# Row gathers without a bounds check in a two-layer graph kernel

### Which function is being tuned?

```python
def L0(h, adj, w_self, w_neigh):                 # graph layer
    s = adj @ h[:, 0]                            # 0 where a row has no neighbour
    return relu(h @ w_self.T + s[:, None] * sum(w_neigh, axis=1)[None, :])

def L1(h, adj, W, a_l, a_r):                     # graph attention, 4 heads of 64
    mask = adj + eye > 0
    Wh = (h @ W).reshape(n, 4, 64)
    sl, sr = einsum(Wh, a_l), einsum(Wh, a_r)
    e = leaky_relu(sl[:, :, None] + sr.T[None], 0.2), -inf outside mask
    return elu(softmax(e) @ Wh)

x = x + L0(relu(layernorm(x)), adj, ...)         # x: 8192 x 256 fp32
x = x + L1(relu(layernorm(x)), adj, ...)         # adj: 8192 x 8192 int32, 0 or 1, one entry in 4096 is 1
```

### What was edited?

The gathers of the second stage lose `bounds_check`. The index of an empty or unused place, so far 16384 or a key's absolute value, is now a row of the table: `UNUSED` is 8192 - 0.75 = 8191.25, written to an unsigned integer; an empty first slot, whose key is negative, becomes 0 by `Relu`. The lists of the first stage use the same constant, and its gathers keep their check.

```diff
-NOWHERE = 16384.0
+PAST = 0.75
...
+    UNUSED = N - PAST
...
 def list_neighbours(k, r):
-    nc.scalar.activation(beyond[r][:, 0:EXTRA], keys[r][:, SORTED + DIRECT:KEYS], ACT.Copy, bias=-NOWHERE
+    nc.scalar.activation(beyond[r][:, 0:EXTRA], keys[r][:, SORTED + DIRECT:KEYS], ACT.Copy, bias=-UNUSED
...
 def pick_extras(k, r):
-    nc.scalar.activation(nbr[r][:, DIRECT:LISTS], tile_ids[r][:], ACT.Copy, bias=NOWHERE
+    nc.scalar.activation(nbr[r][:, DIRECT:LISTS], tile_ids[r][:], ACT.Copy, bias=UNUSED
...
 def gather(k, r):                    # second stage
     nc.gpsimd.indirect_dma_start(
         out=dst, out_offset=None, in_=row_dram[:, :],
-        in_offset=bass.IndirectOffsetOnAxis(ap=lists[r][:, n:n + 1], axis=0),
-        bounds_check=N - 1, oob_is_err=False).then_inc(rows_in[r], 16)
+        in_offset=bass.IndirectOffsetOnAxis(ap=lists[r][:, n:n + 1], axis=0)).then_inc(rows_in[r], 16)
...
 def list_rows(k, r):
-    nc.scalar.activation(lists[r][:, 0:2]..., keys_all[:, two(k, r), 0:1], ACT.Abs
+    nc.scalar.activation(lists[r][:, 0:2]..., keys_all[:, two(k, r), 0:1], ACT.Relu
-    nc.scalar.activation(lists[r][:, 2:2 + EDGES], extra_ids[:, t, :], ACT.Copy, bias=NOWHERE
+    nc.scalar.activation(lists[r][:, 2:2 + EDGES], extra_ids[:, t, :], ACT.Copy, bias=UNUSED
```

More of the change, by code:

```diff
@@ L999, in list_rows @@
                     wait_alone(act, placed, t - RING2 + 1)
-                nc.scalar.activation(lists[r][:, 0:2].rearrange("p (a j) -> p a j", a=2), keys_all[:, two(k, r), 0:1], ACT.Abs
+                nc.scalar.activation(lists[r][:, 0:2].rearrange("p (a j) -> p a j", a=2), keys_all[:, two(k, r), 0:1], ACT.Relu
                                      ).then_inc(lists_ready, 1)
-                nc.scalar.activation(lists[r][:, 2:2 + EDGES], extra_ids[:, t, :], ACT.Copy, bias=NOWHERE
+                nc.scalar.activation(lists[r][:, 2:2 + EDGES], extra_ids[:, t, :], ACT.Copy, bias=UNUSED
                                      ).then_inc(lists_ready, 1)
```

### What did one profiled run look like?

The page is one execution under the profiler, slowest core; times in us unless marked ns, Lnnn a source line. Parts: engine busy times, 40 slices in busy tenths (PEclk is TensorE's granted clock), DMA queues, the critical chain, the costliest instruction groups (busy, mean ns, idle before and its releaser), DMA issues.

```text
span 966.0 us, 14091 instructions
## 1 busy us (share of the span) xinstructions
PE 721.0 (75%) x3473; PEld 464.1 (48%) x3474; DVE 728.1 (75%) x2968; ACT 344.3 (36%) x1225; POOL 361.2 (37%) x430
## 2 busy tenths in 40 slices
PE   1268878767877787777788687777872888888886
PEld 1024545444544554454455454445551656655654
DVE  6666777766777677677667677766763899999997
ACT  1022343333334334334333333433343334433442
POOL 0023233223223223322322232233234777777770
PEclk9988998998989899999879999898986899999999
DMA  9999999999999999999999999999703466666552
GB/s 296 408 424 419 418 421 425 420 423 423 418 423 423 421 421 423 420 402 414 423 399 418 416 401 417 398 423 407 310 21 107 122 172 161 167 166 171 162 162 67
DMA packets 68467, 321.98 MB, mean 333 GB/s; under 512 B 13743, under 2 KB 47628, under 8 KB 52000
## 3 DMA queue, kind: packets, MB, share of 16 engines
q1 hardware_dynamic: 44160, 293.88, 74.9%
q0 software_dynamic: 13824, 17.44, 7.7%
q10 hardware_dynamic: 10400, 9.74, 3.1%
HBM read 308.25 MB, written 17.07 MB: 337 GB/s over the span
## 4 chain that ended last, share of the span: by engine, by line
DMA 60%; DVE 18%; PE 12%; issue 6%; SPq 2%; ACT 1%; POOL 0%; ACTq 0%; POOLq 0%; DVEq 0%
DMA big<-in_adj_dram 59%; PE p_pack L694 9%; DVE big L1112 3%; DVE big L1128 2%; SPq L252 2%; DVE big L1121 2%; DVE p_cnt L1106 1%; DVE big L1079 1%; DMA x_rows<-in_x_dram 1%; ACT big L1014 1%; DVE big L1071 1%; DVE big L1075 1%; DVE big L1102 1%; DVE big L1063 1%; DVE big L1087 1%
## 5 line engine op out<-in xcount | busy, mean ns | idle before, releaser
L694 PE MATMUL p_pack<-big,pack_w 128*128 128x512 fp8e5 x1024 | 291.7, 433 | 148.0 <-DMA big<-in_adj_dram 136.0
L305 POOL DMA_INDIRECT h0g<-h_table,nbr x192 | 192.1, 1001 | 473.8 <-ACT nbr L542 371.0
L694 PEld LDWEIGHTS p_pack<-big,pack_w 128*128 128x128 fp8e5 x1024 | 100.5, 104 | 288.1 <-issue 201.9
L939 POOL DMA_INDIRECT big<-row_table,lists x160 | 159.6, 998 | 63.2 <-issue 40.2
L376 DVE MAX8 tops<-p_pack 128x8 f32<-128x256 f32 x128 | 48.9, 423 | 129.7 <-PE p_pack L694 129.5
L510 ACT ACTIVATE nbr<-keys 128x1 uint32<-128x1 f32 x64 | 13.0, 203 | 350.6 <-DVE keys L411 350.6
L657 PE MATMUL p_u<-wselfT,big 128*128 128x256 f32 x256 | 70.9, 402 | 0.0
L681 PE MATMUL p_row<-w_gat_and_heads,big 128*128 128x264 f32 x256 | 68.1, 389 | 0.6 <-ACT rows L586 0.6
L570 ACT ACTIVATE big<-x_rows,nm,rs 128x256 f32<-128x256 f32 x64 | 38.4, 600 | 62.1 <-DVE nm L482 61.6
L989 PE MATMUL p_u<-big 128*128 128x256 f32 x192 | 48.0, 393 | 14.0 <-DVE big L1112 14.0
L1014 ACT ACTIVATE big<-big 128x136 f32<-128x136 f32 x32 | 10.1, 316 | 132.6 <-DVE big L1075 132.6
(11 more groups left out here) (152 smaller groups left out, 1396.5 us busy)
## 6 DMA issues: line engine op xcount, KB each, us to landing
big<-in_adj_dram SPq DMA_DIRECT2D x128, 2048.0 KB, 18.2
row_table<-rows ACTq DMA_DIRECT2D x64, 132.0 KB, 9.5
big<-row_table SPq DMA_DIRECT2D x32, 264.0 KB, 2.9
x_rows<-in_x_dram SPq DMA_DIRECT2D x8, 1024.0 KB, 12.9
out_dram<-big SPq DMA_DIRECT2D x32, 256.0 KB, 2.7
h0g<-h_table,nbr POOLq DMA_INDIRECT x192, 6.2
big<-row_table,lists POOLq DMA_INDIRECT x160, 3.0
big<-in_L_gnn_w_self_dram ACTq DMA_DIRECT2D x1, 256.0 KB, 5.1
```

The lines of the kernel that those rows point to most:

```text
L305: nc.gpsimd.indirect_dma_start(out=h0g[r][:, j:j + 1], out_offset=None, in_=h0_dram[:, :], in_offset=bass.IndirectOffsetOnAxis(ap=nbr[r][: ...
L694: last = nc.tensor.matmul(p_pack[:], pack_w[:, block_no, :], low_bytes(n % HALVES)[:, i, :], start=(block_no == 0), stop=(block_no == BLOC ...
L939: nc.gpsimd.indirect_dma_start(out=dst, out_offset=None, in_=row_dram[:, :], in_offset=bass.IndirectOffsetOnAxis(ap=lists[r][:, n:n + 1], ...
```

### How long did it take before?

| | |
|---|---|
| time, median of 3 runs | 971.33 us (969.03 to 977.13) |
| profiled execution, span | 966.0 us |
| DVE busy | 728.1 us (75%) |
| PE busy | 721.0 us (75%) |
| POOL busy | 361.2 us (37%) |
| ACT busy | 344.3 us (36%) |
| chain that ended last, DMA of the adjacency matrix | 59% |
| moved by DMA | 321.98 MB |

### Faster or slower?

The edit cost 0.93% of the run time.

| | before | after |
|---|---|---|
| median | 970.26 us (968.62 to 977.13, 16 runs) | 980.47 us (975.57 to 984.07, 16 runs) |
| ratio, 95% interval | | 1.0093 [1.0076, 1.0111] |
| profiled execution, span | 966.0 us | 980.9 us |
| last block of the packing matmul starts | 706.0 us | 722.4 us |
| from there to the end | 260.0 us | 258.5 us |

The kernel became 0.9% slower. The last two times in the table already split the two stages: the first lost 16.4 us in the profiled executions, the second, where the check was removed, gained 1.5. The two profiled executions lie 14.9 us apart, more than the medians (10.2 us), so the traces say where the time goes and the medians how much. Of the 16 times of the kernel before, two are 976.22 and 977.13 us and the others at most 972.02; the trace, with its span of 966.0 us, is not of that longer kind.

What follows compares the result with a forecast made beforehand. The prediction took the adjacency loads on DMA to bound the kernel until about 710 us and VectorE after. Its terms, -1 and +2 us, summed to about nothing, giving 972 us, range 963 to 985.

Steps and rivals of the forecast that it cites:

- DMA bounds the first stage, VectorE the second: Whole kernel: adjacency loads keep DMA 0.99 busy until about 710 us, then VectorE is busy 63.06 of 65 us.
- About 4 MB more in the second stage, which the idle share of the DMA engines takes: Second stage: 129 more rows a pair cost 0.55 us of 16 engines in 6.5, which the idle 0.39 takes.
- A shorter gather can't give more than 6 us: Second stage: VectorE, 97% busy, idles 0.2 us a pair, 6 us in 32 pairs, which caps the gain.
- Some 7,000 small fetches cost 5 ns each, 2 us at most: First stage, DMA full: unused list places fetch four bytes each, about 5 ns a fetch, at most 2 us lost.
- The strongest way to slower: First stage: 7,000 small fetches at 68 ns over 16 engines, 30 us, 1,001 us; slower by over 1% given 0.20.
- about nothing: Whole kernel: the sum of a 1 us gain and a 2 us loss; within 1% given 0.70.

### Why was the prediction right in part and wrong in one term?

The main cause of the loss: in the first stage, where the loads of the adjacency matrix bound the kernel, the new constant lets about 7,000 unused list places all fetch the same float from device memory (an estimate: 4.31 MB more in 1,056-byte rows are 4,080 rows, less some 1,100 empty first slots by the density of the matrix, leaves 2,970 unused places of 384 in 32 pairs, and a tile's own 256 places leave 7,070 in 64 tiles). With that part of the change alone the kernel took 980.56 us where the kernel before took 969.80. In a copy of the kernel before in which the unused places read 256 floats, 128 bytes apart, it took 970.60 us; with all of them reading one float, 981.65. The adjacency loads then run at 393 GB/s from 480 to 680 us and not at 407, and the DMA engines are busy 0.96 and not 1.00 of it.

Point by point:

- *DMA bounds the first stage, VectorE the second.* Right for the executions traced of the two kernels. VectorE is busy 63.07 of 65 us after the change as it was 63.06 before, and the loss came in where DMA is the bound.
- *About 4 MB more in the second stage, which the idle share of the DMA engines takes.* Right. 4.31 MB; the DMA share rose from 0.61 to 0.70, as 0.55 us in 6.5 says, and a gather lands after 3.5 us and not 3.0, while VectorE waits for none between 800 and 930 us in either kernel.
- *A shorter gather can't give more than 6 us.* Right, with the gain forecast at 1 us: a gather went from 998 to 946 ns, and the second stage's edit alone measured 967.71 us beside 969.80, 2.1 us less. That VectorE never waits for a gather is too much said: at the start of the stage it waits twice, 10.7 us before and 10.0 after. And in the trace of a copy of the kernel before that does nothing more than one small VectorE operation a tile and a second write of the float table, 29 of the 160 gathers took over 1.1 us and not 998 ns. VectorE waited 28 times for a gather between 760 and 960 us, and the second stage took 8 us more.
- *Some 7,000 small fetches cost 5 ns each, 2 us at most.* This is the term that failed. It took a transfer's cost to be its own time on a DMA engine. With the first stage's edit alone the kernel took 10.8 us more. The cost stands in another queue's rows, those of the loads. 5 ns for each of 7,000 would be 0.3% of the 16 engines' 670 us; the software queue's share from 30 to 700 us was 0.7% before and 0.6% after, so its rows neither bear out the 5 ns nor show the fetches at all. With addresses 128 bytes apart the same fetches cost nothing that can be measured (970.60 us beside 971.64 without them), so the bound of 2 us would have held for them.
- *The strongest way to slower: a small fetch costs what a row does, 30 us, 1,001 us.* The side was right, the mechanism wrong: with 128 bytes between them the fetches cost nothing that can be measured, so it was not a price for each fetch.
- *972 us, within 1% the likeliest, 963 to 985 us.* The measured 980.47 us lies in the range and 0.9% above the kernel before; but "about nothing" as the sum was wrong, since 1.0093 [1.0076, 1.0111] is a clear loss. That the time still fell within 1% is luck: nothing in the sum held a cost of 10 us, and nothing in it said that such a cost would stay below 1%.

The two halves of the change, each run alone, add up: 10.8 us lost in the first stage and 2.1 gained in the second make 8.7, beside 10.2 measured, within the intervals.

Three things stay open. The loss begins only after 340 to 380 us (the loads first fall behind from 380 us in the kernel after, and from 340 to 360 us, at 385 GB/s, with all places on one float in the copy), though the unused places are there from the first tile on; the kernel before, too, falls from 421 to 410 GB/s at about that time, and nothing that was run tells why. What in the memory the shared address holds up was not isolated: the runs show that 4 bytes between the addresses are too little and 128 bytes enough, and no size between or beyond was tried. And all kernels that lost time read the same spot, the float of row 8191 or those right behind it; that fetches crowded at another spot cost the same was not run. The Trainium skill ("DMA: Bandwidth & Descriptors", section "Latency and other measured facts") tells of copies between tensors in device memory that lose rate when the rows lie at large powers of two from each other, and infers, unverified, that their streams meet in the same channel of the memory. That is another pattern than this one; no run here shows which part of the memory the fetches and the loads meet in.

### What carries over to other kernels?

A placeholder index that names a real row is not the same as one that a check drops: it adds transfers, and when all placeholders name one row, they read one spot of device memory. Here the unused places of the first stage did so at a cost of about 11 us to loads that ran at the DMA bound. Spread the placeholders over addresses (128 bytes apart was enough here, 4 bytes was not), or keep the check where DMA is full; where it had room, in the second stage, 4,080 more rows cost nothing that can be measured. And before changing a constant, look at every stage that uses it: here one constant brought a gain of 2 us in one stage and a loss of 11 in the other.

### What did the runs show of the hardware?

- Fetches of four bytes from one address, or from 1 KB, beside a full stream of loads lowered the stream from 407 to 393 or 403 GB/s (480 to 680 us), with the DMA engines busy 0.96 and 0.99 of the time. The fetches themselves landed as before (6.3 and 6.2 us).
- The profile doesn't tell dropped entries of these small gathers from made ones: the queue shows 0.10 MB and 0.6 to 0.7% in the first stage with and without the 7,000 fetches, while the row gathers do show them (17.44 and 21.75 MB).
- GpSimd took 946 ns for an indirect gather of 128 rows without the bounds check and 998 with it, in the median; the means over the later part of the stage are 973 and 998.
- The same gather with the check can take longer in some executions: in one of 977.97 us 29 of 160 took over 1.1 us, up to 1,497 ns, and VectorE waited for the gathers 28 times. Nothing that was run tells why they take longer.
